# Two-layer decoder on one core: value products in pieces among the causal score chunks, and the raw scores' mask added on VectorE

## The chip, the cores and the metric

The kernel runs on one core of a Trainium2 chip. The metric is the device time in microseconds of one execution, as a median over runs.

## The reference

Two decoder layers work on x of shape 2 x 512 x 128. The change touches the two causal self-attentions of the first layer (the attention itself, and the one inside the feed-forward block), 16 heads of 8 channels each, 512 tokens, two batches:

```python
        attn = jnp.einsum('bhqd,bhkd->bhqk', q, k) * scale
        causal = jnp.triu(jnp.ones((Tc, Tc), dtype=bool), k=1)
        attn = jnp.where(causal, -jnp.inf, attn)
        attn = jax.nn.softmax(attn, axis=-1)
        out = jnp.einsum('bhqk,bhkd->bhqd', attn, v)
        out = out.transpose(0, 2, 1, 3).reshape(Bc, Tc, C)
        return out @ w_proj.T
```

The other stages (cross attention to a context of 154 tokens, two mixtures of eight experts, an attention of the second layer, layer norms) are the same in both kernels.

## The kernel before

Instructions are written out by hand for each engine, and semaphores order them; each engine runs its own list in order. The stages follow one another: the first causal attention, cross attention, the second causal attention, the experts, and the second layer.

**The causal loop.** `causal_attention` runs 16 iterations, one for each pair of heads (8 pairs in each of two batches). Four heads, that is two iterations, make a "quad", whose outputs are handled together. A pair of heads is carried in 64 rows each of a 128-row tile, so a product of one head uses half of TensorE's rows and the two heads' products run side by side. Queries and keys are split into bf16 terms that stand side by side in the 64 rows, so that the products have nearly the precision of f32; two more columns of the query rows hold the negative of the row's largest score, so that the second product of queries and keys comes out with the maximum already subtracted.

Each iteration g has these parts on TensorE:

- `turn_qk(g + 3)` (line 358): eight transposes of queries and keys of a later pair into `bank[0]`. ScalarE's `copy_qkT` (L833) copies them to `qkT`.
- `raw_scores` (L383): for a query tile t of 128 rows and each head, the product of queries with the (t + 1) x 128 keys up to the diagonal, in query-major form. An item is one tile of one head; there are eight items in an iteration, of 128, 256, 384 and 512 columns, twice each. They use three banks in turn, so item n waits for the maximum of item n - 3. TensorE then adds the causal mask to the diagonal block by two products for each head with the constant `halves` (L388). The items run 14 ahead of the iteration (`LEAD`).
- `maximum` on VectorE (L1296): the maximum of the item over its columns. After the eighth item of a pair of heads two small operations (L1302, L1303) write the negative maximum into the query rows.
- `turn_qm(g + 1)` (L369): four transposes of the queries with their maxima; ScalarE copies them (`copy_qmT`, L837).
- `scores(g, c)` for the chunks c = 0, 1, 2 (L401, masks L408): key-major scores with the maximum subtracted, for key blocks of 128. Chunk 0 is key block 0, chunk 1 key blocks 1 and 3, chunk 2 key block 2. They use three banks in turn; ScalarE takes the exponentials (`exps`, L844) into `pT`.
- `values(quad)` (L425): once in two iterations, four heads' products of values and exponentials for all four key blocks of 512, 384, 256 and 128 query columns, in f32, summed in `bank[7]`. It waits for all exponentials of the quad.
- `copy_quad` on VectorE (L1209) copies the sum, `turn_outputs` (L433) transposes it in the odd iteration, and `outputs` on VectorE (L1216, L1219) divides by the sums of the exponentials. At the end of batch 0 `turn_tokens` (L440), ScalarE's copy and `project_out` (L448) follow, and VectorE adds the projection to x (L1201); the first values of batch 1 wait for that, since they use the same bank.

In an iteration with an even number the list of TensorE before is: chunk 0, a raw pair of 512, chunk 1, a raw pair of 128, query turns, chunk 2, a raw pair of 256, all values of the last quad, key and query turns, a raw pair of 384. An odd one has `turn_outputs` after the 512 pair and no values.

VectorE's list is: the eight maxima in the items' order, with the small operations after the 512 pair; in odd iterations the copy of the quad in front and `outputs` after two maxima.

The cross attention between the two loops has an operation of the kind that the change uses (L1349): it adds a mask from SBUF to scores in PSUM, writes the sum out and takes its extreme, in 128 calls of 154 columns. In the trace it is a CUSTOM_DVE_ANT_0 and a DVE_READ_ACCUMULATOR2_ANT behind it.

## Time and profile before

| what | value |
|---|---|
| median of three runs | 717.96 us (714.4 to 718.64) |
| the profiled execution | 713.23 us |
| its span, first to last instruction | 711.2 us |
| mean granted clock of TensorE | 0.913 |
| first causal loop, first key turns to last value products | some 37 to 152 us |
| second causal loop | some 335 to 449 us |

Times in rows are microseconds from the span's start unless marked ns. PE is TensorE's matrix products, PEld its weight loads, DVE is VectorE, ACT ScalarE, POOL GpSimd, SP the engine that issues the loads. Durations of products are modelled and contain their way through the array, so they overlap; the distance of two starts is the better measure. In the chain of waits each piece is the time that this instruction held up the end.

### The profile page before, as it was taken

What the parts mean: (1) busy time and instruction counts of PE and PEld (TensorE: products, weight loads), DVE (VectorE), ACT (ScalarE), POOL (GpSimd) and SP (SyncE); (2) the same over time, 40 slices, a digit from 0 to 9 for tenths busy, and PEclk for the clock granted to TensorE, in tenths of its full rate; (3) what the DMA queues carried; (4) which work ended last, traced back from release to release, by engine and by line L of the source; (5) the groups of instructions that cost most, each with busy time, mean ns of one, the idle gap of its engine ahead of it and who ended that gap; (6) DMA issues with size and microseconds to landing.
All of it is one profiled execution on the core that took longest, in us unless ns stands there. A gap on an engine that the chain in (4) does not pass through costs nothing.

```text
span 711.2 us, 12365 instructions
## 1 busy us (share of the span) xinstructions
PE 576.9 (81%) x4604; PEld 364.4 (51%) x4604; DVE 360.3 (51%) x1346; ACT 361.5 (51%) x878; POOL 100.8 (14%) x186
## 2 busy tenths in 40 slices
PE   4678888758997899753888888599939679999996
PEld 3344445433445444442544544377736456767675
DVE  5856766744562245475666765655460553412112
ACT  3736756736771667313576665344456236443431
POOL 2492000002551245206100000000000000000000
PEclk9958999999999879976599999989979769999998
DMA  7400000000000000051000000000000000000000
GB/s 229 146 1 2 2 2 1 2 1 1 1 1 1 0 1 2 0 187 50 1 2 2 2 1 2 0 1 1 1 0 1 0 2 0 1 1 16 1 0 16
DMA packets 9530, 12.15 MB, mean 17 GB/s; under 512 B 2296, under 2 KB 7168, under 8 KB 9216
## 3 DMA queue, kind: packets, MB, share of 16 engines
q1 hardware_dynamic: 9472, 11.37, 5.1%
q8 instruction: 37, 0.61, 0.4%
q14 instruction: 21, 0.17, 0.1%
HBM read 10.84 MB, written 0.52 MB: 16 GB/s over the span
## 4 chain that ended last, share of the span: by engine, by line
PE 66%; DVE 21%; ACT 9%; issue 3%; DMA 1%; SPq 0%; DVEq 0%; ACTq 0%
PE bank L604 12%; PE bank L594 12%; DVE top L1296 7%; PE bank L425 5%; PE bank L509 4%; PE bank L358 3%; PE bank L525 3%; PE bank L383 3%; PE bank L540 2%; PE bank L497 2%; PE bank L325 2%; PE bank L401 2%; PE bank L388 2%; ACT pT L844 2%; PE bank L369 1%
## 5 line engine op out<-in xcount | busy, mean ns | idle before, releaser
L1296 DVE TENSOR_REDUCE top<-bank 128x1 f32<-128x128 f32 (+3 forms) x256 | 113.4, 485 | 68.5 <-PE bank L388 67.0
L844 ACT ACTIVATE pT<-bank 128x512 f32<-128x512 f32 (+1 forms) x192 | 91.3, 532 | 34.5 <-PE bank L408 34.5
L935 ACT ACTIVATE wide<-bank,cols 128x512 f32<-128x512 f32 x64 | 43.5, 687 | 50.2 <-PE bank L594 50.2
L383 PE MATMUL bank<-qkT 64*128 64x128 bf16 (+3 forms) x256 | 61.8, 329 | 7.5 <-DVE top L1296 2.3
L604 PEld LDWEIGHTS bank<-values_x,wide 128*128 128x128 f32 x512 | 59.5, 192 | 7.2 <-issue 6.9
L884 ACT ACTIVATE pT<-pT,xneg 128x154 f32<-128x154 f32 x128 | 53.0, 416 | 17.0 <-DVE xneg L1349 10.9
L1444 DVE SCALAR_TENSOR_TENSOR z<-bank,gate,z 128x128 f32<-128x128 f32 x64 | 18.0, 345 | 85.9 <-PE bank L604 85.9
L1349 DVE CUSTOM_DVE_ANT_0 pT<-bank,mask 128x154 f32<-128x154 f32 x128 | 35.2, 313 | 51.3 <-PE bank L509 51.2
L604 PE MATMUL bank<-values_x,wide 128*128 128x128 f32 x512 | 59.6, 275 | 0.0
L594 PE MATMUL bank<-zT,early 128*128 128x512 f32 x128 | 59.3, 607 | 0.0
L833 ACT COPY qkT<-bank 128x1024 bf16<-128x1024 bf16 x32 | 32.4, 1012 | 49.0 <-PE bank L358 47.9
L388 PE MATMUL bank<-halves 64*128 64x128 bf16 x512 | 50.1, 234 | 0.0
L401 PE MATMUL bank<-qmT,qkT 64*128 64x512 bf16 (+3 forms) x256 | 46.8, 318 | 2.3 <-ACT pT L844 1.5
L509 PE MATMUL bank<-kTx,wide 64*128 64x154 f32 x256 | 40.9, 358 | 3.7 <-DVE xneg L1349 2.3
L1108 POOL TENSOR_TENSOR o_quad<-pT,xrs 128x52 f32<-128x52 f32 x64 | 17.4, 272 | 179.9 <-DVE xrs L1357 179.9
L425 PE MATMUL bank<-pT,v 128*9 128x128 f32 (+3 forms) x512 | 39.0, 446 | 3.2 <-ACT pT L844 3.1
L509 PEld LDWEIGHTS bank<-kTx,wide 64*128 64x128 f32 x256 | 25.0, 198 | 29.7 <-DVE xneg L1349 17.1
L1111 POOL TENSOR_TENSOR pT<-pT,xrs 128x256 f32<-128x256 f32 x64 | 39.2, 613 | 0.0
L408 PE MATMUL bank<-halves 64*128 64x128 bf16 x512 | 37.9, 226 | 0.0
L604 PEld LDWEIGHTS bank<-w_l,wide 128*128 128x128 f32 x256 | 32.5, 200 | 10.5 <-issue 6.7
L594 PEld LDWEIGHTS bank<-zT,early 128*128 128x128 f32 x128 | 23.8, 195 | 25.1 <-issue 24.8
L525 PE MATMUL bank<-con,pT 128*128 128x128 f32 x128 | 29.1, 312 | 8.1 <-DVE pT L1364 8.0
(255 smaller groups left out, 1003.3 us busy)
## 6 DMA issues: line engine op xcount, KB each, us to landing
early<-in_we SPq DMA_DIRECT2D x1, 2048.0 KB, 7.9
w_l<-in_w SPq DMA_DIRECT2D x1, 1024.0 KB, 6.5
x<-in_x SPq DMA_DIRECT2D x1, 512.0 KB, 4.3
early<-in_xWk SPq DMA_DIRECT2D x1, 512.0 KB, 5.7
early<-in_xWv SPq DMA_DIRECT2D x1, 512.0 KB, 5.7
early<-in_xWq SPq DMA_DIRECT2D x1, 512.0 KB, 8.3
early<-in_xWo SPq DMA_DIRECT2D x1, 512.0 KB, 8.7
out_x<-x SPq DMA_DIRECT2D x2, 256.0 KB, 2.3
```

The source lines that it names most:

```text
L383: mm(bank[1 + (n_item + hh) % 3][:, 0:(t + 1) * P], qkT[r, g % 4, t * P:t * P + P], qkT[r, g % 4, TOK:TOK + (t + 1) * P], start=True, stop ...
L388: last = mm(bank[1 + (n_item + hh) % 3][:, t * P:(t + 1) * P], halves[r, a, :], halves[r, 4 + a, :], start=False, stop=(a == 1))
L401: mm(bank[4 + m % 3][:, at:at + (NT - j) * P], qkT[r, g % 4, TOK + j * P:TOK + j * P + P], qmT[r, g % 2, j * P:TOK], start=True, stop=False)
L425: last = mm(bank[7][32 * i:32 * i + VW, j * P:TOK], v9[:, b, j, 4 * k + i, :], pT[:, g % 3, i % 2, PT_AT[j]:PT_AT[j] + w], start=(j == 0), ...
L509: last = mm(bank[2 * (g % 2) + hh][:, 0:CTX], qTx[r, c, t * P:t * P + P], kTx[r, b, c, :], start=True, stop=True)
L525: last = tr(o[:, at:at + P], xp[:, g % 4, hh, 0:P], ident)
L594: mm(bank[2 + m % 4][:], w1[n][:, f * P:f * P + P], zT[:, b, :], start=True, stop=True).then_inc(S("h_full"), 1)
L604: last = mm(bank[6 + g % 2][:, t * P:t * P + P], hT[:, (g * fc + c) % 8, t * P:t * P + P], w2[n][:, e * fc + c, :], start=(c == 0), stop=( ...
L844: af(pT[:, g % 3, hh, at:at + w], bank[4 + m % 3][:, 0:w], ACT.Exp)\
L884: last = af(xp[:, g % 4, hh, 0:CTX], xs[:, g % 2, hh, :], ACT.Exp, bias=xneg[:, g % 2, hh:hh + 1], scale=-1.0, accum_out=xsum[:, g % 4, hh ...
L935: ins = af(hT[:, m % 8, :], bank[2 + m % 4][:], ACT.Silu, bias=be1[:, f:f + 1])
L1296: v.tensor_reduce(top[:, g % 2, t, hh:hh + 1], bank[1 + n_item % 3][:, 0:w], AX, ALU.max)\
```

## The change

1. The value products of a quad are split by key block: block 0 after the first raw pair (512), block 1 after the second (128), blocks 2 and 3 after the third (256). In the iteration that starts batch 1's values (g = 10, `first`), `project_out` stands in the first place, block 0 in the second and blocks 1 to 3 in the third.
2. The key and query turns of the pair three later (`turn_qk(g + 3)`) stand behind the last raw pair (384) of an iteration, in all iterations.
3. The mask products of the raw scores go. VectorE adds the mask and takes the maximum in one call (`tensor_tensor_reduce`), with the mask as a constant of 512 columns in `con` and a scratch tile in the space of `rest`, and waits for the maximum of the item two before, whose half of the scratch tile it uses again. `con` grows from 128 to 384 KB, `half` shrinks from 384 to 256 KB.

```diff
-C_ID, C_COS, C_SIN, C_TRI, C_END = 0, 128, 160, 192, 256
+C_ID, C_CAUSAL, C_COS, C_SIN, C_TRI, C_END = 0, 128, 640, 672, 704, 768
...
+        causal = con[:, C_CAUSAL:C_CAUSAL + TOK]
...
-        halves = sb("halves", [P, 6, P], BF)
+        halves = sb("halves", [P, 4, P], BF)
...
+        s_scr = rest_b[:, 0].rearrange("p i n d -> p (i n d)")[:, 0:TOK].bitcast(BF).rearrange("p (i n) -> p i n", i=2)
...
                             mm(bank[1 + (n_item + hh) % 3][:, 0:(t + 1) * P], qkT[r, g % 4, t * P:t * P + P],
-                               qkT[r, g % 4, TOK:TOK + (t + 1) * P], start=True, stop=False)
-                        for a in range(2):
-                            for hh in range(2):
-                                r = slice(SLOT * hh, SLOT * hh + SLOT)
-                                last = mm(bank[1 + (n_item + hh) % 3][:, t * P:(t + 1) * P], halves[r, a, :],
-                                          halves[r, 4 + a, :], start=False, stop=(a == 1))
-                                if a == 1:
-                                    last.then_inc(S("raw_full"), 1)
+                               qkT[r, g % 4, TOK:TOK + (t + 1) * P], start=True, stop=True).then_inc(S("raw_full"), 1)
...
-                def values(quad):
+                def values(quad, blocks):
 
                     b, k = divmod(quad, NQ)
-                    if k:
-                        pe.wait_ge(S("o_done"), quad)
-                    elif b:
-                        pe.wait_ge(x_added, 2 * s + b)
-                    pe.wait_ge(S("pT_ready"), 6 * (2 * quad + 2))
-                    for j in range(NT):
+                    if 0 in blocks:
+                        if k:
+                            pe.wait_ge(S("o_done"), quad)
+                        elif b:
+                            pe.wait_ge(x_added, 2 * s + b)
+                        pe.wait_ge(S("pT_ready"), 6 * (2 * quad + 2))
+                    for j in blocks:
...
-                    last.then_inc(S("o_full"), 1)
+                    if NT - 1 in blocks:
+                        last.then_inc(S("o_full"), 1)
...
+                    new = not odd and quad
+                    first = quad == NQ + 1
                     pe.wait_ge(S("qm_turned"), g + 1)
                     scores(g, 0)
                     raw_scores(at, 2)
                     if odd and quad:
                         turn_outputs(quad - 1)
-                    elif quad == NQ + 1:
+                    elif new and first:
                         project_out(0)
+                    elif new:
+                        values(quad - 1, (0,))
                     scores(g, 1)
                     raw_scores(at + 2, 2)
+                    if new:
+                        values(quad - 1, (0,) if first else (1,))
                     if g + 1 < NG:
                         turn_qm(g + 1)
                     scores(g, 2)
                     raw_scores(at + 4, 2)
-                    if not odd and quad:
-                        values(quad - 1)
+                    if new:
+                        values(quad - 1, (1, 2, 3) if first else (2, 3))
                     elif quad == NQ:
                         turn_tokens(0)
+                    raw_scores(at + 6, 2)
                     if g + 3 < NG:
                         turn_qk(g + 3)
-                    raw_scores(at + 6, 2)
-                values(NB * NQ - 1)
+                values(NB * NQ - 1, range(NT))
...
-                    v.tensor_reduce(top[:, g % 2, t, hh:hh + 1], bank[1 + n_item % 3][:, 0:w], AX, ALU.max)\
+                    if n_item >= 2:
+                        dve.wait_ge(S("max_done"), n_item - 1)
+                    v.tensor_tensor_reduce(s_scr[:, i % 2, 0:w], bank[1 + n_item % 3][:, 0:w], causal[:, TOK - w:TOK],
+                                           1.0, LOWEST, ALU.add, ALU.max, top[:, g % 2, t, hh:hh + 1])\
                         .then_inc(S("max_done"), 1)
```

How the lists of the engines change in a steady iteration with an even number is seen at two places. The first is TensorE from the query turns to the last raw pair, before (L369 query turns, L401 score chunk and its masks L408, L383 raw scores and their masks L388, L425 values by key block, L358 key and query turns):

```order
L369 MATMUL bank<-ident_bf,slots 128x128 x4
L401 MATMUL bank<-qmT,qkT 128x256 x2
L408 MATMUL bank<-halves 128x128 x4
L383 MATMUL bank<-qkT 128x256 x2
L388 MATMUL bank<-halves 128x128 x4
L425 MATMUL bank<-pT,v 9x512 x4
L425 MATMUL bank<-pT,v 9x384 x4
L425 MATMUL bank<-pT,v 9x256 x4
L425 MATMUL bank<-pT,v 9x128 x4
L358 MATMUL bank<-ident_bf,slots 128x128 x8
L383 MATMUL bank<-qkT 128x384 x2
L388 MATMUL bank<-halves 128x128 x4
```

The same part of the changed kernel's TensorE list, from the raw pair of 512 on, in two pieces (the line numbers are the changed kernel's: L385 raw scores, L421 values, L396 and L403 score chunks and masks, L371 query turns, L360 key and query turns):

```order
L385 MATMUL bank<-qkT 128x512 x2
L421 MATMUL bank<-pT,v 9x512 x4
L396 MATMUL bank<-qmT,qkT 128x384 x2
L403 MATMUL bank<-halves 128x128 x4
L396 MATMUL bank<-qmT,qkT 128x128 x2
L403 MATMUL bank<-halves 128x128 x4
L385 MATMUL bank<-qkT 128x128 x2
L421 MATMUL bank<-pT,v 9x384 x4
```

Here follows its second piece:

```order
L371 MATMUL bank<-ident_bf,slots 128x128 x4
L396 MATMUL bank<-qmT,qkT 128x256 x2
L403 MATMUL bank<-halves 128x128 x4
L385 MATMUL bank<-qkT 128x256 x2
L421 MATMUL bank<-pT,v 9x256 x4
L421 MATMUL bank<-pT,v 9x128 x4
L385 MATMUL bank<-qkT 128x384 x2
L360 MATMUL bank<-ident_bf,slots 128x128 x8
```

The values of 512 and 384 columns now stand ahead of the query turns, those of 256 and 128 behind the 256 raw pair, the eight turns behind the 384 raw pair, and no mask stands behind a raw pair.

The second place is VectorE's list around the copy of the quad, with the semaphores that each instruction waits for. Before:

```order
L1296 TENSOR_REDUCE top<-bank 128x1 [waits a0_raw_full] x6
L1209 COPY o_quad<-bank 128x512 [waits a0_o_full]
L1296 TENSOR_REDUCE top<-bank 128x1 [waits a0_raw_full] x2
L1302 TENSOR_SCALAR slots<-top 128x4x2 [waits a0_max_done]
L1303 SCALAR_TENSOR_TENSOR slots<-top,slots 128x4x2 [waits dve_own]
```

And in the changed kernel (ISA rows are the add-and-maximum and, behind it, the read of its accumulator into `top`):

```order
L1301 ISA rest,top<-bank,con 128x384 [waits a0_max_done,a0_raw_full]
L1301 ISA top 128x1
L1212 COPY o_quad<-bank 128x512 [waits a0_o_full]
L1301 ISA rest,top<-bank,con 128x512 [waits a0_max_done,a0_raw_full]
L1301 ISA top 128x1
L1301 ISA rest,top<-bank,con 128x512 [waits a0_max_done,a0_raw_full]
L1301 ISA top 128x1
L1308 TENSOR_SCALAR slots<-top 128x4x2 [waits a0_max_done]
L1309 SCALAR_TENSOR_TENSOR slots<-top,slots 128x4x2 [waits dve_own]
```

The order of VectorE's work is the same; each maximum has become two instructions with a wait more.

## Rows read from the trace of the kernel before

**Rows 1.** The page: bandwidth in 40 slices, and one of the costliest groups
```profile
GB/s 229 146 1 2 2 2 1 2 1 1 1 1 1 0 1 2 0 187 50 1 2 2 2 1 2 0 1 1 1 0 1 0 2 0 1 1 16 1 0 16
...
L833 ACT COPY qkT<-bank 128x1024 bf16<-128x1024 bf16 x32 | 32.4, 1012 | 49.0 <-PE bank L358 47.9
```
**Rows 2.** Windows: stretch, busy us of each engine, granted clock (PEclk), DMA, GB/s
```profile
35.20:55.60 20.40, 15.14 (x137) 9.46 (x137) 11.98 (x30) 8.08 (x13) 19.08 (x23) 0.50 0.01 2
...
59.10:62.40 3.30, 3.30 (x36) 2.18 (x33) 1.29 (x4) 2.21 (x4) 0.00 (x0) 0.50 0.00 0
...
78.43:91.16 12.73, 10.60 (x160) 6.03 (x164) 8.61 (x23) 8.37 (x18) 0.00 (x0) 1.00 0.01 1
...
352.60:437.90 85.30, 70.15 (x1028) 40.79 (x1027) 58.35 (x155) 56.08 (x109) 0.00 (x0) 1.00 0.01 2
434.00:437.90 3.90, 2.32 (x37) 1.64 (x39) 3.07 (x8) 2.48 (x7) 0.00 (x0) 1.00 0.00 0
438.00:441.20 3.20, 3.20 (x26) 0.65 (x26) 0.00 (x0) 1.02 (x3) 0.00 (x0) 0.50 0.02 5
```
**Rows 3.** The whole chain of waits: start, us, what (value bursts of loop one)
```profile
78.43 2.27 PE bank L425 x32
...
91.16 2.27 PE bank L425 x32
...
103.81 2.27 PE bank L425 x32
...
118.14 2.34 PE bank L425 x32
...
143.02 2.31 PE bank L425 x32
```
**Rows 4.** The chain of waits inside one pair of iterations: start, us, what
```profile
80.70 0.55 PE bank L358 x8
...
82.69 0.61 DVE o_quad L1209
...
84.59 1.07 ACT pT L844 x2
...
88.42 1.30 DVE top L1296 x2
...
89.74 0.20 DVE slots L1302
...
90.21 0.40 PE bank L369 x4
```
**Rows 5.** VectorE in order of time; in brackets idle time before and its releaser
```profile
81.67 1.02 DVE L1296 TENSOR_REDUCE top<-bank 128x1 f32<-128x384 f32 x2 [2.45 <-PE bank L388]
```
**Rows 6.** TensorE in order of time, around a raw pair of 384 columns
```profile
86.83 0.34 PE L383 MATMUL bank<-qkT 64*128 64x384 bf16 x2
87.00 0.28 PE L388 MATMUL bank<-halves 64*128 64x128 bf16 x4
87.11 0.38 PE L401 MATMUL bank<-qmT,qkT 64*128 64x512 bf16 x2
```
**Rows 7.** VectorE's groups by shape: busy us, mean ns of one, idle before
```profile
L1296 DVE TENSOR_REDUCE top<-bank 128x1 f32<-128x512 f32 x64 | 41.1, 685 | 2.7 <-PE bank L388 1.4
L1349 DVE CUSTOM_DVE_ANT_0 pT<-bank,mask 128x154 f32<-128x154 f32 x128 | 35.2, 313 | 51.3 <-PE bank L509 51.2
...
L1296 DVE TENSOR_REDUCE top<-bank 128x1 f32<-128x128 f32 x64 | 15.4, 282 | 8.2 <-PE bank L388 8.2
```
**Rows 8.** VectorE in order of time, cross attention's masked extremes
```profile
170.60 0.32 DVE L1349 CUSTOM_DVE_ANT_0 pT<-bank,mask 128x154 f32<-128x154 f32 x1 [7.22 <-PE bank L509]
170.84 0.08 DVE L1349 DVE_READ_ACCUMULATOR2_ANT xneg<- 128x1 f32 x1
170.84 0.31 DVE L1349 CUSTOM_DVE_ANT_0 pT<-bank,mask 128x154 f32<-128x154 f32 x1
...
171.20 0.32 DVE L1349 CUSTOM_DVE_ANT_0 pT<-bank,mask 128x154 f32<-128x154 f32 x1
```

More of the change, by code:

```diff
@@ L207, in decoder @@
             ("con", con[:], a["con"]),
-            ("half", flat[:, 0:6 * P], a["half"]),
+            ("half", flat[:, 0:4 * P], a["half"]),
             ("att0", w_qkv[0][:], a["w_qkvT"]),
@@ L1175, in make_constants @@
                 loaded(dve, "half")
-                v.tensor_copy(halves[:].rearrange("p a n -> p (a n)"), flat[:, 0:6 * P])
+                v.tensor_copy(halves[:].rearrange("p a n -> p (a n)"), flat[:, 0:4 * P])
                 v.tensor_copy(ident_bf[:], ident).then_inc(setup, 1)
@@ L1566 @@
     con = np.zeros((P, C_END), np.float32)
-    half = np.zeros((P, 6 * P), np.float32)
+    half = np.zeros((P, 4 * P), np.float32)
     r = np.arange(P)
@@ L1573 @@
         half[:, (2 + i) * P:(3 + i) * P] = np.where(key <= r[None, :], 0.0, -3.0e38)
-        half[:, (4 + i) * P:(5 + i) * P] = np.where(r[None, :] <= key, 0.0, -3.0e38)
+    con[:, C_CAUSAL + TOK - P:C_CAUSAL + TOK] = np.where(r[None, :] <= r[:, None], 0.0, -3.0e38)
     freqs = np.float32(32.0) ** (-np.arange(0, HD, 2, dtype=np.float32) / np.float32(HD))
```

## Prediction

> **What bounds the kernel now.** I read the page first (TensorE busy 81% of a 711.2 us span), then the whole chain of waits, the chain inside one pair of iterations, VectorE's order in time there, and last the granted clock by stretch. The page's share says little here, since it is a mean over stages with different limits; the change touches only the two causal loops (some 37 to 152 us and 335 to 449 us).
>
> Inside a loop the reader should look at the distance from one value-product burst to the next, which is two iterations ("a pair"): 78.43 to 91.16 is 12.73 us, 91.16 to 103.81 is 12.65, 118.14 to 143.02 is two pairs in 24.88; only 103.81 to 118.14, where batch 1 takes over, is longer, 14.33 [rows 3]. In the pair from 78.43 no engine is full: TensorE 10.60 of 12.73 us (those durations overlap and contain the pipeline), VectorE 8.61, ScalarE 8.37, at the high clock throughout [rows 2]. So a ring of waits bounds it, not an engine. The ring is seen in the chain of one pair: the burst (2.27 us), eight turns (0.55), then two 384-column maxima on VectorE (1.02), the copy of the four heads' output (0.61), exponentials, two 512-column maxima (1.30), two small operations, query turns (0.40), and the burst again [rows 3 to 5]. While the burst and the turns run, VectorE has nothing: it idles 2.45 us and is released by the mask product of a raw score [rows 5]. Then the roles change and TensorE waits for VectorE. Each engine stands still in its turn.
>
> **The change, part by part.**
>
> *Masks out of TensorE.* Four mask products per pair of raw items go, two at a time side by side: 87.00 to 87.11, 0.11 us [rows 6], so 0.055 us per 128 columns at the high clock and twice that at the low one. There are 128 such groups, 14 us of TensorE time; only what lies on the ring counts, and it is left out of the new ring below. Before the first iteration of each loop seven groups lie on the way, at the low clock (0.50) [rows 2]: of their 1.5 us I count half, 0.7 us per loop.
>
> *Masks into VectorE.* 256 plain maxima become an add-and-maximum that is two instructions, the main one and a read of its accumulator. The kernel has that operation in its cross attention: 313 ns for 154 columns [rows 7], plus 0.08 us for the read [rows 8]. A plain maximum goes from 282 ns at 128 columns to 685 ns at 512 [rows 7], 1.05 ns a column, hence 309 ns at 154: the main instruction costs the same within 4 ns. What counts is start to start: the second main instruction starts at 170.84, at the same moment as the first one's read, 0.24 us after the first [rows 8], or 0.08 over its columns' time; two plain ones of 384 columns take 1.02 us [rows 5], of which the second lasts some 0.55, so its start to start is 0.47, 0.07 over. The lead of 0.01 I round up to 0.02 us each, 0.3 us a pair. Lower bound: nothing, since no column is saved. Upper bound: the pair boundary at 170.84 to 171.20, 0.36 us [rows 8], +0.12 us each; there other waits are mixed in, so I take +0.02, the undisturbed row. The added wait is for the item before the last, whose scratch row is used again: in one queue that one is nearly always over when its turn comes; at the shortest pitch I allow 0.02 us for it. Behind it in the queue stand only later maxima and the small operations.
>
> The Trainium skill, VectorE: DVE Perf Modes, The DRAIN you can't avoid, says that the next VectorE operation does not start until the pipe of the one before is empty, and that operations should be few. By that rule each read would stand in line with its 0.08 us and the sum would be that of the second rival. The trace disagrees: main and read start together at 170.84 [rows 8].
>
> *Values in pieces.* The burst's 1280 columns per head split 512, 384, 256, 128, so 2.27 us becomes 0.91, 0.68, and 0.45 plus 0.23. Between the pieces stand raw items that feed VectorE. Each change from 64-row products to full ones or back costs about 0.1 us more. In the iteration at the batch border nothing is gained: the first piece waits there for the output projection's addition in any case.
>
> *Turns last.* The eight key and query turns move behind the last raw pair, so the 384-column maxima no longer wait for them; what is late next is ScalarE, which copies the turned data before it can take the next scores.
>
> *Constants.* 128 KB more are loaded in front and the cast at the start is shorter; VectorE is not waiting on either in the profile. I take 0, bounds 0 to +0.6 us (131 KB at the 229 GB/s of the first slice [rows 1]).
>
> **The new ring, laid out by hand** from an iteration's start, all at the high clock: turned data land 0.25, copy 1.01 [rows 1], first exponential 0.54 (half of 1.07) [rows 4], which makes 1.80; second score chunk with masks and a 128 raw pair 0.60; value block 1 0.68; query turns 0.40; third chunk and the 256 raw pair 0.33; value blocks 2 and 3 with a change 0.78; 384 raw pair and its landing 0.36: 4.95. Now VectorE: 1.02, the copy 0.61, 1.30, the four dearer maxima 0.08, two small operations with gaps 0.50: 8.46. Then turns, third chunk and 256 raw pair 0.73, one 256 maximum until a bank is free 0.55, second 384 raw and eight turns 0.71: 10.45 us. Columns are priced by [rows 6], the pieces of the burst by the split above, 0.1 is an estimate for each change of product shape (90.21's four turns hold one), and 0.2 to 0.25 for what a product takes to reach its reader (0.34 us shown for 384 columns [rows 6] less their 0.16). Value block 0 lies in TensorE's wait for the first exponential. Against 12.7 that is 2.25 us less per pair; VectorE's 8.9 and ScalarE's 8.4 still fit.
>
> Eight bursts a loop stand in seven intervals, of which the border's and the last, where no raw scores are left, gain nothing. The five regular ones give 11.2 us, the loop's start 0.7, the batch border 0: 11.9, in two loops 24 us.
>
> **What takes some of it back: the clock.** TensorE starts each loop at the low level, 0.50 from 35.20 to 55.60; in the second loop it is 1.00 all through 352.60 to 437.90 [rows 2]. It rose to stay in the first loop behind 59.10 to 62.40, where TensorE was busy without a break (3.30 of 3.30); it fell at 438, behind 3.9 us with TensorE busy 2.32, and stayed low over a burst that kept it busy 3.20 of 3.20 us [rows 2]. With the raw masks gone from the first iterations, and the first burst in pieces, such an unbroken stretch comes later. At the low level TensorE itself becomes the bound. Its own work of a pair at the high one is 2 x (raw 0.55 + scores with masks 0.99 + turns 0.67) by the price of [rows 6], the burst 2.27, four f32 turns of two passes 0.44 and nine changes of shape 0.9: 8.0 us, so 16.0 at the low one, 5.6 more than the ring. Half a pair later is about 2 us a loop (bounds 0 and 5.6). And at the batch border, the longest interval, TensorE stands longest, so I expect a fall there in most runs, with 2 us lost (0 to 4). That is 4 a loop, 8 in all, bounds 0 and 19.
>
> Sum: 24 - 8 = 16 us. The profiled execution took 713.23 us with 2 us around its span, so 697; the runs' median is 717.96, 4.7 above it, and I apply the difference to the median: 702 us. Both ends: -24 with a little more start gives 692; all clock costs with the dearer constants give 713.
>
> **Rivals.**
> 1. *The clock never settles (slower).* If gaps between the smaller pieces drop the clock in each pair, the pair lies between 10.4 and 16.0. The point that decides is a low level for over 40% of the loop, 10.4 + 0.4 x 5.6 = 12.7. At 70% a pair is 14.3, +1.6 us in 12 pairs (all intervals but each loop's last), some +19: 737; at 55%, +10: 728. I take 730. For it: TensorE loses work, and it fell at 438. Against: the pairs before have pauses too and hold 1.00 from 352.60 on [rows 2], and the shorter pair keeps the density. The Trainium skill, TensorE: Matmul & The Clock Gate, A second HAM failure mode: psum-queue depth-cycling, describes such a loop, where short idle moments between groups of products make the clock swing; in this trace the loop with those moments held the high level.
> 2. *The maximum is dearer.* At +0.12 us for each item the five on the ring add 0.6: 11.0 a pair, 7 us less gain, 709; with the reads in line as well (+0.20) VectorE's 16 items a pair fill it at 11.9, 1.45 more in ten pairs, 14 less: 716. I take 713. For it: 0.36 at a boundary with waits; against: 0.24 inside the pair of heads [rows 8].
> 3. *The pieces don't free VectorE.* Block 0 needs the previous iteration's last exponentials, which lie behind a copy of query turns on ScalarE; the old burst came an iteration's most part later. For it: TensorE reaches block 0 soon after the iteration's start; against: ScalarE is busy 8.4 us a pair, and has room in 10.4. If it is missed by one exponential and its landing, 0.54 + 0.2, 12 pairs give 9 us less gain: 711.
>
> **How the numbers follow.** Forecast 0.70 (own range 692 to 709); rival 2 0.14; rival 3 0.09; rival 1 0.07. One per cent, about what a measurement here can tell from none, is 7.2 us, so faster means under 710.8. Faster: 0.70 + 0.04 of rival 2 + 0.05 of rival 3 = 0.79, same 0.10 + 0.04 = 0.14, slower 0.07. The range reaches from the lower end with a little over for a clock that rises as early as now, 691, to most of rivals 2 and 3, 714.
>
> **What would show it.** Right: value pieces of one quad start 10 to 10.8 us after those of the last; VectorE's idle time before the 384-column maximum falls from 2.45 us to under 1; main instructions of 512 columns start 0.61 us apart; a low clock for a few us more at each loop's start. Wrong: pairs over 11.5 us, reads that begin after the main instruction has ended, or clock 0.50 in the middle of a loop away from the batch border.

## The result, and the profile after

The changed kernel takes 690.16 us (median of four runs, 686.63 to 692.92) against 717.17 for the kernel before in the same runs: a ratio of 0.9625, 95% interval 0.957 to 0.968. A second comparison (the last experiment below) gave 691.02 and a ratio of 0.9687, 0.9647 to 0.9726. The forecast was 702.0, range 691 to 714: the direction is right and the time lies just under the range.

The profiled execution took 692.92 us with a span of 690.9, so from profile to profile 20.3 us are gone. The first view is windows of the changed kernel: stretch and length, busy us of each engine with the count of instructions, granted clock, DMA share, GB/s. They answer to [rows 2].

```profile
35.30:55.80 20.50, 14.74 (x106) 7.90 (x107) 13.48 (x55) 9.26 (x15) 18.99 (x22) 0.50 0.00 1
56.00:70.11 14.11, 12.02 (x156) 6.09 (x154) 11.66 (x55) 11.14 (x22) 2.78 (x3) 1.00 0.01 3
70.11:80.60 10.49, 9.46 (x126) 4.74 (x124) 8.73 (x39) 8.37 (x17) 0.00 (x0) 1.00 0.01 2
...
91.09:103.60 12.51, 9.74 (x130) 5.07 (x128) 10.52 (x45) 10.27 (x20) 0.00 (x0) 1.00 0.00 1
103.70:106.90 3.20, 3.12 (x22) 2.50 (x22) 0.00 (x0) 0.07 (x1) 0.00 (x0) 0.50 0.00 0
...
324.80:349.20 24.40, 20.64 (x146) 10.33 (x146) 14.78 (x69) 13.23 (x22) 5.47 (x7) 0.50 0.00 1
349.40:393.60 44.20, 38.06 (x502) 19.85 (x499) 35.62 (x160) 33.94 (x65) 0.00 (x0) 1.00 0.01 2
```

A pair of iterations (70.11 to 80.60) is 10.49 us long where it was 12.73. Nothing in it became cheaper on VectorE (8.61 us busy before, 8.73 now) or ScalarE (8.37 both times); TensorE's busy time fell by 1.1 us with the masks, and the other 1.1 us is time in which it waited. What each part of the change is worth doesn't follow from this split; the experiments show it. Next, TensorE in order of time over one pair (start, us, line, operation, count; in brackets idle time before and its releaser):

```profile
79.95 0.39 PE L396 MATMUL bank<-qmT,qkT 64*128 64x512 bf16 x2
...
80.60 1.05 PE L421 MATMUL bank<-pT,v 128*9 128x512 f32 x8
...
82.22 0.83 PE L421 MATMUL bank<-pT,v 128*9 128x384 f32 x8
82.99 0.40 PE L371 MATMUL bank<-ident_bf,slots 128*128 128x128 bf16 x4
...
83.75 0.84 PE L421 MATMUL bank<-pT,v 128*9 128x256 f32 x16
84.52 0.34 PE L385 MATMUL bank<-qkT 64*128 64x384 bf16 x2
84.79 0.62 PE L360 MATMUL bank<-ident_bf,wide 128*128 128x128 bf16 x8
...
88.27 0.40 PE L371 MATMUL bank<-ident_bf,wide 128*128 128x128 bf16 x4 [0.41 <-DVE wide L1309]
...
90.44 0.39 PE L396 MATMUL bank<-qmT,qkT 64*128 64x512 bf16 x2
...
91.09 1.05 PE L421 MATMUL bank<-pT,v 128*9 128x512 f32 x8
```

The burst that stood as one piece of 2.27 us [rows 3] starts at 80.60, 82.22 and 83.75, no piece has a wait in brackets, and the 384-column raw pair (84.52) follows the last piece at once, ahead of the turns (84.79). VectorE in the same stretch answers to [rows 5]:

```profile
80.70 0.69 DVE L1301 CUSTOM_DVE_ANT_0 rest<-bank,con 128x512 bf16<-128x512 f32 x1 [0.33 <-PE bank L385]
81.32 0.08 DVE L1301 DVE_READ_ACCUMULATOR2_ANT top<- 128x1 f32 x1
81.32 0.69 DVE L1301 CUSTOM_DVE_ANT_0 rest<-bank,con 128x512 bf16<-128x512 f32 x1
...
83.86 0.43 DVE L1301 CUSTOM_DVE_ANT_0 rest<-bank,con 128x256 bf16<-128x256 f32 x1 [0.96 <-PE bank L385]
...
84.89 0.56 DVE L1301 CUSTOM_DVE_ANT_0 rest<-bank,con 128x384 bf16<-128x384 f32 x1 [0.26 <-PE bank L385]
...
85.86 0.69 DVE L1212 COPY o_quad<-bank 128x512 f32<-128x512 f32 x1
```

The idle time before the 384-column maximum is 0.26 us where it was 2.45. The read of the accumulator starts with the next main instruction (both 81.32), 0.62 us after the main instruction before it. By shape (busy us, mean ns of one, idle before), answering to [rows 7]:

```profile
L1301 DVE CUSTOM_DVE_ANT_0 rest<-bank,con 128x512 bf16<-128x512 f32 x64 | 41.5, 686 | 7.5 <-PE bank L385 7.4
...
L1301 DVE DVE_READ_ACCUMULATOR2_ANT top<- 128x1 f32 x256 | 21.3, 83 | 0.0
...
L1301 DVE CUSTOM_DVE_ANT_0 rest<-bank,con 128x128 bf16<-128x128 f32 x64 | 16.0, 286 | 11.9 <-PE bank L385 11.6 <-issue 0.3
```

The same maxima took 685 and 282 ns without the mask [rows 7].

**Where the 20.3 us come from.** I cut each loop at the first product of score chunk 0 of an iteration, which both traces show: the start (first key turns to iteration 0), iterations 0 and 1, the five regular pairs, the pair in which batch 1 takes over (iterations 10 and 11), and the tail (iteration 14 to the last values). In us:

| stage | before, loop 1 / 2 | after, loop 1 / 2 | difference | forecast per loop |
|---|---|---|---|---|
| start | 11.3 / 10.7 | 9.2 / 9.2 | -2.1 / -1.5 | -0.7 |
| iterations 0 and 1 | 13.9 / 11.7 | 12.9 / 12.8 | -1.0 / +1.1 | +2 (clock) |
| five regular pairs | 63.3 / 63.2 | 51.8 / 53.0 | -11.4 / -10.2 | -11.2 |
| batch border | 14.1 / 14.1 | 16.1 / 17.2 | +2.0 / +3.1 | 0, and +2 (clock) |
| tail | 13.2 / 14.8 | 11.8 / 11.8 | -1.4 / -3.0 | 0 |
| whole loop | 115.7 / 114.6 | 101.9 / 104.1 | -13.8 / -10.5 | -8 |

Ahead of, between and behind the loops the stretches are 36.6, 182.2 and 262.2 us before, and 36.9, 186.1 and 262.0 after: 4.0 us longer in all, nearly all of it in code that the change doesn't touch. So the loops gave 24.3 us and the stretch between them took 4 back.

### The profile page after: what moved, and what is told of

The parts are those of the page before. It is cut to its first block and busy times, and to the rows that moved or that the text cites. A ratio compares the mean times of both kernels' runs of the same rounds, so it can differ in the third digit from the quotient of the medians.

```text
span 690.9 us, 11847 instructions
## 1 busy us (share of the span) xinstructions
PE 566.8 (82%) x4092; PEld 347.2 (50%) x4092; DVE 361.2 (52%) x1602; ACT 361.2 (52%) x878; POOL 101.0 (15%) x186
## 5 line engine op out<-in xcount | busy, mean ns | idle before, releaser
L1301 DVE CUSTOM_DVE_ANT_0 rest<-bank,con 128x128 bf16<-128x128 f32 (+3 forms) x256 | 113.6, 487 | 46.9 <-PE bank L385 40.6
L847 ACT ACTIVATE pT<-bank 128x512 f32<-128x512 f32 (+1 forms) x192 | 91.2, 531 | 22.1 <-PE bank L403 22.1
L887 ACT ACTIVATE pT<-pT,xneg 128x154 f32<-128x154 f32 x128 | 53.0, 416 | 15.4 <-DVE xneg L1355 12.2
L385 PE MATMUL bank<-qkT 64*128 64x128 bf16 (+3 forms) x256 | 53.8, 336 | 5.0 <-ACT qkT L836 2.2
L421 PE MATMUL bank<-pT,v 128*9 128x128 f32 (+3 forms) x512 | 44.3, 450 | 5.5 <-ACT pT L847 3.1
L396 PE MATMUL bank<-qmT,qkT 64*128 64x512 bf16 (+3 forms) x256 | 44.7, 328 | 1.7 <-ACT pT L847 1.5
L512 PE MATMUL bank<-kTx,wide 64*128 64x154 f32 x256 | 38.8, 340 | 3.7 <-DVE xneg L1355 2.3
L607 PEld LDWEIGHTS bank<-w_l,wide 128*128 128x128 f32 x256 | 32.5, 200 | 10.5 <-issue 6.7
L403 PE MATMUL bank<-halves 64*128 64x128 bf16 x512 | 37.3, 231 | 0.0
L607 PE MATMUL bank<-w_l,wide 128*128 128x128 f32 x256 | 32.8, 285 | 3.0 <-ACT wide L936 3.0
```

The costliest lines, as they stand in the source:

```text
L385: mm(bank[1 + (n_item + hh) % 3][:, 0:(t + 1) * P], qkT[r, g % 4, t * P:t * P + P], qkT[r, g % 4, TOK:TOK + (t + 1) * P], start=True, stop ...
L396: mm(bank[4 + m % 3][:, at:at + (NT - j) * P], qkT[r, g % 4, TOK + j * P:TOK + j * P + P], qmT[r, g % 2, j * P:TOK], start=True, stop=False)
L403: last = mm(bank[4 + m % 3][:, at:at + P], halves[r, a, :], halves[r, 2 + a, :], start=False, stop=(a == 1))
L421: last = mm(bank[7][32 * i:32 * i + VW, j * P:TOK], v9[:, b, j, 4 * k + i, :], pT[:, g % 3, i % 2, PT_AT[j]:PT_AT[j] + w], start=(j == 0), ...
L512: last = mm(bank[2 * (g % 2) + hh][:, 0:CTX], qTx[r, c, t * P:t * P + P], kTx[r, b, c, :], start=True, stop=True)
L607: last = mm(bank[6 + g % 2][:, t * P:t * P + P], hT[:, (g * fc + c) % 8, t * P:t * P + P], w2[n][:, e * fc + c, :], start=(c == 0), stop=( ...
```

## The experiments

The theory is the ring of waits: each part of the change shortens one place of the ring, so a pair comes out at 10.45 us, and the clock gives some back at start and border. Its rivals are those of the prediction. The first four kernels do the parts singly and in twos.

**Mask alone.** The changed kernel with the burst and the place of the turns as before:

```diff
...
-                    elif new:
-                        values(quad - 1, (0,))
...
-                    if new:
-                        values(quad - 1, (0,) if first else (1,))
...
-                    if new:
-                        values(quad - 1, (1, 2, 3) if first else (2, 3))
+                    if not odd and quad:
+                        values(quad - 1)
...
-                    raw_scores(at + 6, 2)
                     if g + 3 < NG:
                         turn_qk(g + 3)
+                    raw_scores(at + 6, 2)
```

> The kernel before with the mask on VectorE alone; values in one burst and the turns in their old place. Theory 'ring' (each change takes its own piece out of the ring of waits, and the pieces add up): four mask groups on the ring go, against 0.02 us for each of five maxima, so a regular pair goes from 12.7 to about 12.3, with the first iterations some 1.5 us shorter a loop; 6 to 9 us in all, 709. Rival 'VectorE's gap' (only the 2.45 us in which VectorE has nothing to do is worth anything, and the split fills it): the pair stays within 0.1 of 12.7 and the total within 3 us of before.

**Pieces alone.** The kernel before, with the values split by key block as in the changed kernel:

```diff
...
+                    elif new:
+                        values(quad - 1, (0,))
...
+                    if new:
+                        values(quad - 1, (0,) if first else (1,))
...
-                    if not odd and quad:
-                        values(quad - 1)
+                    if new:
+                        values(quad - 1, (1, 2, 3) if first else (2, 3))
...
```

> The kernel before with the values in pieces alone; raw masks on TensorE and the turns ahead of the last raw pair as before. Theory 'ring': 11.5 to 11.7 us a regular pair, about 1.1 less; the batch border 1 us longer; 8 to 10 us in all, 708. Rival 'VectorE's gap': the split gives nearly the whole 2.2 us, 10.5 to 10.8 a pair, and 20 us or more in all, under 698.

**Late turns alone.** The kernel before, with its turns moved:

```diff
-                    if g + 3 < NG:
-                        turn_qk(g + 3)
                     raw_scores(at + 6, 2)
+                    if g + 3 < NG:
+                        turn_qk(g + 3)
```

> The kernel before with the eight key and query turns behind the last raw pair of an iteration alone. Theory 'ring': the turns' 0.55 us leave the way to the 384-column maxima, 12.0 to 12.2 us a regular pair; 4 to 6 us in all, 712. Rival 'VectorE's gap': the burst still stands in front of the 384 pair, so the pair loses at most 0.2 us and the total stays within 3 us of before.

**Pieces and late turns.** The changed kernel with the raw masks left on TensorE and a plain maximum (the masks' products alone are shown):

```diff
-                               qkT[r, g % 4, TOK:TOK + (t + 1) * P], start=True, stop=True).then_inc(S("raw_full"), 1)
+                               qkT[r, g % 4, TOK:TOK + (t + 1) * P], start=True, stop=False)
+                        for a in range(2):
+                            for hh in range(2):
+                                r = slice(SLOT * hh, SLOT * hh + SLOT)
+                                last = mm(bank[1 + (n_item + hh) % 3][:, t * P:(t + 1) * P], halves[r, a, :],
+                                          halves[r, 4 + a, :], start=False, stop=(a == 1))
...
```

> The changed kernel with the raw masks still made on TensorE: values in pieces and late turns together. Theory 'ring': 11.0 to 11.2 us a regular pair, the sum of the two parts; 14 to 17 us in all, 702. Rival 'VectorE's gap': as the split alone, 10.5 to 10.8 a pair. If the clock made the result (a rival on the cause of the larger gain): the pairs as here, but the loop's first iterations are at the low level for less time than in the kernel with the masks on VectorE, since TensorE has more to do, and most of the 27 us is there already, under 695.

**Mask and pieces.** The changed kernel with its turns put back ahead of the last raw pair, to price the late turns inside the combination:

```diff
-                    raw_scores(at + 6, 2)
                     if g + 3 < NG:
                         turn_qk(g + 3)
+                    raw_scores(at + 6, 2)
```

> The changed kernel with the key and query turns ahead of the last raw pair again, so the mask and the split without the third part. Late turns alone made the pair 0.6 us shorter and the total no better. Theory 'ring' (each part takes its own piece out): 11.2 us a regular pair against 10.5, some 6 us more in all than the changed kernel, 696. Rival 'late turns are worth nothing' (the total of the run with them alone): the pair stays at 10.5 to 10.7 and the total within 2 us of 690.

What the five measured, with the stages of their traces (loop 1 / loop 2, us):

| kernel | median us | ratio to before, 95% | regular pair | start | border | tail |
|---|---|---|---|---|---|---|
| before | | 1 | 12.7 | 11.3 / 10.7 | 14.1 / 14.1 | 13.2 / 14.8 |
| mask | 707.53 | 0.988, 0.9833 to 0.9927 | 12.3 | 9.2 / 9.3 | 15.0 / 14.5 | 14.2 / 14.5 |
| pieces | 704.02 | 0.9837, 0.9786 to 0.9888 | 11.8 | 11.3 / 10.7 | 15.1 / 15.1 | 13.5 / 12.1 |
| late turns | 714.07 | 0.998, 0.9946 to 1.0014 | 12.1 | 11.3 / 10.7 | 15.4 / 15.4 | 14.9 / 14.8 |
| pieces, late turns | 706.0 | 0.985, 0.9793 to 0.9906 | 11.1 | 11.3 / 10.7 | 15.3 / 17.8 | 13.2 / 13.8 |
| mask, pieces | 696.65 | 0.9757, 0.9712 to 0.9801 | 11.2 | 9.2 / 9.2 | 17.4 / 17.3 | 13.5 / 13.4 |
| all three (the change) | 690.16 | 0.9625, 0.957 to 0.968 | 10.5 | 9.2 / 9.2 | 16.1 / 17.2 | 11.8 / 11.8 |

In the regular pairs the parts add up: alone they take off 0.4 (mask), 0.9 (pieces) and 0.6 (late turns), 1.9 of the 2.2 that all three take off. The pairs came within 0.1 us of the expectations' figures. That speaks for a ring, where shortening any one place shortens the round. VectorE's gap alone, which only pieces and late turns close, doesn't carry it: the mask shortens the pair with the gap still there, and from 11.1 to 10.5 when it is gone. Nor does the clock at the loops' beginning: with pieces and late turns that rival wanted a total under 695 us, and 706.0 was measured.

In the totals they don't add up: the five missed their expectations by 0.7 to 4.0 us, some over and some under, and the late turns alone are worth nothing that can be measured. Windows of that kernel, columns as above, show why:

```profile
330.30:367.70 37.40, 27.70 (x248) 16.36 (x252) 22.08 (x51) 15.97 (x28) 11.04 (x13) 0.50 0.00 1
367.90:380.00 12.10, 10.29 (x160) 5.96 (x156) 8.60 (x23) 8.26 (x16) 0.00 (x0) 1.00 0.01 1
```

Its pair is 12.1 us at the high clock, but in the second loop the clock stayed at 0.50 until 367.7, where the kernel before had it at 1.00 from 352.6 on [rows 2]; iterations 0 to 3 took 28.6 us there against 24.3, and the border 1.3 us more. That is more than the 3 us that five pairs give in a loop. In the first loop the border (1.3) and the tail (1.7, at 0.50 from 149.3 on) take the 3 us back. Put on top of mask and pieces the same move gives 6.5 us in the total (696.65 to 690.16) and 9.5 in the two loops of the profiles (215.5 to 206.0).

The start column separates cleanly: 9.2 or 9.3 us in every kernel of the table with the mask on VectorE, 10.7 or 11.3 in every one with it on TensorE. What the mask is worth there has nothing to do with the other two parts.

**No raw mask.** The changed kernel with a plain maximum and no mask on the raw scores (the maximum then also sees the later keys of the diagonal block), which prices the maximum's two instructions and added wait:

```diff
-                    if n_item >= 2:
-                        dve.wait_ge(S("max_done"), n_item - 1)
-                    v.tensor_tensor_reduce(s_scr[:, i % 2, 0:w], bank[1 + n_item % 3][:, 0:w], causal[:, TOK - w:TOK],
-                                           1.0, LOWEST, ALU.add, ALU.max, top[:, g % 2, t, hh:hh + 1])\
+                    v.tensor_reduce(top[:, g % 2, t, hh:hh + 1], bank[1 + n_item % 3][:, 0:w], AX, ALU.max)\
```

> The changed kernel with a plain maximum in place of the add-and-maximum: the raw scores get no mask at all, so the maximum of a row also sees the 128-column block's later keys; the softmax itself still masks them. It measures what the mask on VectorE costs. Theory 'the read overlaps': 10.4 us a regular pair against 10.5, and 1 to 2 us in all, 688. Rival 'the read stands in line' (0.08 us more for each maximum): the pair falls to 10.0 or 10.1, 5 to 6 us in all, 684.

Measured: 684.02 us, ratio 0.9547 (0.9511 to 0.9583). By the total the dearer maximum would cost 6 us, the figure of the rival in which the reads stand in line. By the stages it costs next to nothing: a regular pair is 10.4 us against 10.5, and both loops together 204.6 against 206.0. The rest lies outside the loops, where the kernels are alike: 180.6 against 186.1 us between them and 258.6 against 262.0 behind. VectorE's groups of this kernel by shape show the small price directly:

```profile
L1299 DVE TENSOR_REDUCE top<-bank 128x1 f32<-128x512 f32 x64 | 41.1, 684 | 8.3 <-PE bank L385 8.1
...
L1299 DVE TENSOR_REDUCE top<-bank 128x1 f32<-128x128 f32 x64 | 15.4, 282 | 11.2 <-PE bank L385 11.2
```

684 against 686 ns, 282 against 286, and the read of 83 ns lies beside the next main instruction.

**The batch border.** The changed kernel with two instructions moved: ScalarE copies the turned tokens behind the third exponentials of the iteration before, and VectorE adds the projection two maxima earlier:

```diff
-                    if g == NP + 2:
-                        copy_oT(0)
...
                     exps(g, 2)
+                    if g == NP + 1:
+                        copy_oT(0)
...
-                        if n_item == at + 4 and g == NP + 2:
+                        if n_item == at + 2 and g == NP + 2:
```

> The changed kernel with two moves at the batch border alone: ScalarE copies batch 0's turned output one iteration earlier (behind the last exponentials of the ninth iteration in place of behind the first ones of the next), and VectorE adds the projection two maxima earlier. Theory: the border pair (16.1 and 17.2 us, 14.1 before) is long because TensorE stands there 2.0 us for that copy and 1.2 us for the addition, and the clock falls on that; without the waits 12 to 13 us and no fall in most runs, 7 to 9 us in all, 682. Rival: the border is long because of the projection's own work and the pieces' other order (block 0 a place later), then it stays above 15 us and the total within 2 us of the changed kernel.

Measured: 680.84 us, ratio 0.9519 (0.9469 to 0.9569), the fastest kernel of the study, 9.3 us under the change's 690.16. The border in the changed kernel, TensorE in order of time:

```profile
101.05 0.39 PE L396 MATMUL bank<-qmT,qkT 64*128 64x512 bf16 x2
...
103.78 2.05 PE L445 MATMUL bank<-w_proj,oT 128*128 128x128 f32 x8 [2.01 <-ACT oT L852]
...
108.10 1.05 PE L421 MATMUL bank<-pT,v 128*9 128x512 f32 x8 [1.20 <-DVE x L1204]
...
117.18 0.39 PE L396 MATMUL bank<-qmT,qkT 64*128 64x512 bf16 x2
```

And with the two instructions moved:

```profile
104.14 0.39 PE L396 MATMUL bank<-qmT,qkT 64*128 64x512 bf16 x2
...
104.79 1.16 PE L445 MATMUL bank<-w_proj,oT 128*128 128x128 f32 x8
...
107.28 1.05 PE L421 MATMUL bank<-pT,v 128*9 128x512 f32 x8 [0.73 <-DVE x L1204]
...
116.36 0.39 PE L396 MATMUL bank<-qmT,qkT 64*128 64x512 bf16 x2
```

From chunk 0 of iteration 10 to that of iteration 12 it was 16.13 us and is 12.22 (in loop 2 17.2 and 12.2). TensorE waited 2.01 us for ScalarE's copy; about the end of that wait the clock fell to 0.50 (103.70 to 106.90, first fence), and the projection's products took 2.05 us instead of 1.16. Without that wait the clock held 1.00 through the border, as the window of that kernel shows:

```profile
104.20:116.30 12.10, 10.34 (x133) 5.66 (x132) 9.39 (x41) 8.36 (x16) 0.00 (x0) 1.00 0.01 2
```

Of the 8.9 us that the two borders lose, 0.47 each is the shorter second wait and 2.01 each the first one (2.01 us in loop 2 as well); what is left, 1.4 us in loop 1 and 2.5 in loop 2, goes with the low clock behind it.

The 9.3 us of the total are close to this 8.9 by chance. In the profile of this kernel the loops are only 6.7 us shorter than the change's (199.2 against 206.0), since in loop 1 the clock rose later (iterations 0 to 3 took 26.0 us against 23.4) and was low again in the tail (13.5 against 11.8); and the stretches between and behind the loops, whose code is the same, came out 3.0 and 3.2 us shorter (183.1 and 258.8).

**Border and no raw mask together**, the edits of the last two at once (no mask on the raw scores again), to see whether their gains in total add up:

> The border's two moves and the plain maximum without a raw mask together. By the pairs measured apart (10.4 and 12.2 for the border) the loops give 1.5 us less than with the border's moves alone: 679. Rival: the 6 us that the run without the raw mask gained over the changed kernel came from the maximum and add up with the border's 9 us: 675.

Measured: 681.14 us, ratio 0.9559 (0.9497 to 0.962): no faster than the border's edit alone. So the 6 us that leaving the mask out seemed to give belong to the stretches outside the loops of those runs, and the reading by stages holds. The border's edit shows the same from its other side: on top of the kernel without the mask it gives 2.9 us in the total (684.02 to 681.14), yet its two borders are 8.7 us shorter (33.0 to 24.3), while the stretch between the loops is 5.6 us longer (180.6 to 186.2). What repeats is the 9 us at the borders, not the total.

**Filler ahead of the loops.** Products that nobody reads (20 ahead of loop 1, 36 ahead of loop 2, 512 columns each) in front of the first key turns, to have the high clock for the start:

```diff
+FILL = {0: 20, 2: 36}
...
+                for _ in range(FILL[s]):
+                    mm(bank[7][:], ident_bf[:], halves[:].rearrange("p a n -> p (a n)"), start=True, stop=True)
                 turn_qk(0)
```

> The changed kernel with products that nobody reads (20 of 512 columns ahead of the first loop, 36 ahead of the second, into the bank that the values use later), laid into the time in which TensorE has nothing to do before the first turns. Theory 'the clock at the loop's start costs' (as the prediction had it, 2 us a loop, and more for the stretch that both kernels run at the low level): with the high clock from the first turns the way to the third iteration (22.1 us from the first turns in both loops) shrinks by 3 us or more a loop, 6 us in all, 684. Rival 'the clock costs little there' (VectorE and ScalarE are the bound in these iterations, or it falls again at once): under 1 us a loop, 688 to 691.

Measured: 689.59 us, ratio 0.9633 (0.9593 to 0.9673), the change's own time, as the rival had it. Windows of loop 1's beginning:

```profile
32.00:37.40 5.40, 4.82 (x25) 2.31 (x24) 4.66 (x10) 3.93 (x12) 0.95 (x1) 1.00 0.01 5
37.50:43.60 6.10, 3.88 (x35) 2.09 (x34) 3.82 (x17) 3.04 (x3) 5.54 (x8) 1.00 0.00 0
43.80:64.00 20.20, 16.27 (x118) 7.67 (x120) 13.92 (x56) 10.23 (x19) 15.10 (x18) 0.50 0.00 1
64.20:80.00 15.80, 14.24 (x194) 7.16 (x192) 12.52 (x55) 12.46 (x24) 0.00 (x0) 1.00 0.01 3
```

The filler did keep the clock up (1.00 until 43.60, where the change has 0.50 from 35.30 on) and the starts became 1.0 and 1.9 us shorter. But in the start itself TensorE was busy only 3.88 of 6.10 us (GpSimd 5.54), and behind that the clock fell for the next 20 us: iterations 0 to 3 took 26.9 us in loop 1 where the change needs 23.4. In loop 2 it fell too, 6.7 us behind the first key turns (330.4). Here a high clock bought ahead of a stretch that leaves TensorE waiting wasn't kept.

**The changed kernel again**, five rounds, to see what repeats:

> The changed kernel once more, for a second profile and more runs. Theory 'what lies outside the loops moves by the clock from run to run': the regular pairs are 10.5 us again and the loops within 3 us of the first profile (101.9 and 104.1 us), while the stretch between the loops (186.1) or that behind them (262.0) differs by 2 to 6 us with no change in the code. Rival 'it is a property of the kernel': both stretches come within 1 us of the first profile.

Measured: 691.02 us (689.45 to 695.33, six runs) against 714.87 (eleven runs), ratio 0.9687 (0.9647 to 0.9726). The stretches between and behind the loops came out at 186.2 and 261.9 us in its profile, within 0.1 of the first one. I had expected one of them to move by 2 to 6 us from run to run; over these two profiles their lengths belong to the kernel, as the rival had it. What differed lay in the loops, 101.8 and 100.8: in the second loop iterations 0 to 3 took 22.1 instead of 24.4 us and the border 16.1 instead of 17.2. Together they gave 27.7 us against the profile of before, where the first profile had 24.3.

## Why the prediction came out as it did

**The ring: right.** Laid out by hand it was 10.45 us a pair; 10.49 was measured, and 11.2 us per loop for five pairs became 11.4 and 10.2. Its legs came out too: 4.94 us from an iteration's start to the first 384-column maximum (79.95 to 84.89; 4.95 forecast), 3.38 from there through VectorE to the next query turns (88.27; 3.51), and 2.17 back to an iteration's start (90.44; 1.99). So part of the agreement within half a per cent is two misses that cancel. The signs named for it came: pieces of one quad 10.49 us after those of the last, the idle time of 2.45 at 0.26, main instructions 0.62 us apart, no low clock inside the loops but at start and border. A low clock for a few us more at the start came in loop 2 of the first profile alone.

**Rival 2 (dearer maximum) and rival 3 (pieces that don't free VectorE): fell.** A pair with plain maxima is 0.1 us shorter, not 0.6 or more, and no piece of the values waits in a regular pair. The reads do not stand in line: read and next main instruction start together (81.32), and leaving out all 256 reads took 1.4 us off both loops. The Trainium skill, VectorE: DVE Perf Modes, The DRAIN you can't avoid, has the next operation wait until the pipe of the one before is empty, but adds that an operation which is not held starts earlier; the prediction cited the first half alone, and the trace fits the second.

**Rival 1 (the clock never settles): fell.** The clock held 1.00 from 56.00 to 103.60 in loop 1, over four regular pairs at the new pitch. TensorE was busy 9.46 of 10.49 us there, a denser pair than the 10.60 of 12.73 before. The Trainium skill, TensorE: Matmul & The Clock Gate, A second HAM failure mode: psum-queue depth-cycling, tells of a loop whose short idle moments make the clock swing; this loop, with shorter gaps between smaller pieces, did not. Once in the study the clock did fall among regular pairs: with the mask alone it was at 0.50 from 388.8 to 392.0 in loop 2, which made that pair 12.75 us long instead of 12.3.

**The border: near in size, partly by luck, and its cause now shown.** No gain and 2 us for a fall of the clock stood in the sum; 2.0 and 3.1 came. But not all of it is the clock: with the pieces alone both borders are 1.0 us longer (15.1) at a clock of 1.00 throughout, and there TensorE's block 0 waits 1.17 us for the projection's addition, a wait that the burst at its later place did not have. The forecast had the first piece wait there at no cost. The low level lasted twice as long in loop 2 (393.7 to 400.5). The fall lies behind a wait of 2.01 us for a copy that ScalarE holds in a late place of its list, and goes with that wait.

**What failed, in the order of size per loop:**

- *"The last [interval], where no raw scores are left, gain[s] nothing".* The tail gained 1.4 and 3.0 us. TensorE in the tail of the kernel before:

```profile
142.29 0.40 PE L369 MATMUL bank<-ident_bf,wide 128*128 128x128 bf16 x4 [1.25 <-DVE wide L1303]
...
142.95 2.34 PE L425 MATMUL bank<-pT,v 128*9 128x512 f32 x32
```

  There is a wait for the last maxima, 1.25 us, and behind it the whole burst. In the changed kernel value blocks 0 and 1 stand ahead of those turns, inside that time:

```profile
127.99 1.05 PE L421 MATMUL bank<-pT,v 128*9 128x512 f32 x8
...
129.51 0.83 PE L421 MATMUL bank<-pT,v 128*9 128x384 f32 x8
130.28 0.40 PE L371 MATMUL bank<-ident_bf,wide 128*128 128x128 bf16 x4
...
130.93 0.84 PE L421 MATMUL bank<-pT,v 128*9 128x256 f32 x16
```

  The turns at 130.28 have no wait left. The kernel with the pieces alone bears this out: its tail in loop 2, at the high clock, is 12.1 us, where that of loop 1 before was 13.2. I had asked what the pieces do for raw scores and forgot that they also fill TensorE's waits. The other 1.6 us of loop 2 is the clock, which was low there in the kernel before and not in the changed one: its tail is 14.8 in loop 2 and 13.2 in loop 1.
- *"Half a pair later is about 2 us a loop"*, the clock at the start. Nothing of it came on the whole: iterations 0 and 1 are 1.0 us shorter in one loop and 1.1 longer in the other. I had seen rightly what TensorE does ahead of the rise: it was busy 3.09 of 3.20 us and 3.40 of 3.40 in the windows that end the two low stretches of the changed kernel:

```profile
52.60:55.80 3.20, 3.09 (x28) 1.82 (x29) 1.76 (x7) 2.00 (x3) 3.13 (x5) 0.50 0.00 0
...
345.80:349.20 3.40, 3.40 (x25) 1.28 (x24) 1.96 (x7) 2.00 (x3) 0.00 (x0) 0.50 0.00 0
```

  But that such a stretch comes later without the masks was wrong. In loop 1 it came sooner, and the clock held from 56.00 on, where the kernel before was low again at 59.10 to 62.40 [rows 2]; in loop 2 it came later, and in the second profile sooner again (iterations 0 and 1 in 11.7).
- *"Of their 1.5 us I count half"*, the masks ahead of the first iteration. The starts became 2.1 and 1.5 us shorter. Loop 1's start, the kernel before:

```profile
36.57:47.84 11.27, 8.21 (x69) 4.67 (x71) 5.94 (x14) 3.62 (x4) 10.39 (x12) 0.50 0.01 1
```

  And the changed kernel:

```profile
36.86:46.11 9.25, 6.75 (x43) 3.41 (x43) 4.98 (x25) 3.62 (x4) 8.38 (x12) 0.50 0.01 2
```

  TensorE's busy time fell by 1.46 us, as priced, and all of it counted, in loop 1 and in loop 2. The 0.6 us more in loop 1 go with one row of VectorE: in the kernel before the first small operation behind the eighth maximum (L1302, at 44.56) takes 1.14 us in loop 1, while GpSimd is at work, and 0.18 in loop 2; in the changed kernel it takes 0.38 and 0.19. The three other kernels with the mask on TensorE have it at 1.15 or 1.16 in loop 1 too, and starts of 11.3. What holds it was not tried.
- *The median.* I added 4.7 us because before's profiled run lay that far under its median. The changed kernel's profiled run lay 2.8 us above its own. One profile's distance from a median says nothing of the next kernel's; over the eleven runs of before in the last comparison the median, 714.87, is only 1.6 us above the profiled run.

The first three make some 10.5 us over both loops against the forecast. Loop 2's longer border and one slow pair (11.6 behind the late rise of its clock) took 2 back, and the stretch between the loops 4; that leaves 4.3 in the profile (697.2 forecast, 692.92 measured). The fourth makes the other 7.5 of the 11.8 us between 702.0 and 690.16.

**Open.** Why the stretches outside the loops differ from kernel to kernel (180.5 to 188.2 us between the loops over the kernels here) with the same code. Their length goes with the time that the clock records have at the low level. Between the loops it is 180.5 and 180.6 us in the two kernels with 31 us at 0.50, 182.2 with 33 (before), 183.1 in two with 37, 186.1 to 186.2 in four profiles with 40 (the change's two among them; 183.8 in the mask alone, also with 40), and 188.2 with 52. Behind the loops it is 258.6 to 258.8 with 27 to 31 us, 259.4 to 259.6 with 34 to 38, and 261.9 to 262.2 with 45 (before and the change alike). The kernel with the filler is left out. So the clock very likely carries the 4 us that the stretch between took back; but no run changed that stretch alone, and what sets the clock there is not shown. Mask and late turns without pieces were not tried.

## What to carry to other kernels

Where no engine is full, write the ring of waits down with durations from rows, close it, and price each edit by what it takes off one round; that came out within half a per cent here, and within 0.2 us on each of three legs. Do the same for the ends and the border of the loop, since work cut into pieces fills other engines' waits there too, and a wait of two microseconds in a loop that is otherwise dense can cost about as much again in clock. Judge an experiment by the stage that it changes: two kernels here differed by 6 us in total for reasons outside the code that was edited.

## What the hardware showed that I had not expected

Two instructions, moved by a few places in ScalarE's and VectorE's lists, took 8.9 us out of the two borders, more than a third of the 24.3 that the whole change took out of the loops, because the wait that the first of them removes is the one behind which the clock fell. And the clock could not be bought: held up by the filler until 43.60, it was at 0.50 again from 43.80 to 64.00, behind a stretch with TensorE busy 3.88 of 6.10 us, while the same kernel held 1.00 from 64.20 on at 14.24 of 15.80.
